# Graph attention on one core: probabilities turned in 32x32 blocks and moved by DMAs, values as the stationary operand

### Which function is being tuned?

```python
q, k, v = ((x @ W).reshape(8, 1354, 256) for W in (Wq, Wk, Wv))   # a plain reshape of (1354, 2048)
a = einsum('hnd,hmd->hnm', q, k) * 256 ** -0.5
a = a + adj + adj
mask = adj == 0.0
a = softmax(where(mask, -1000000.0, a), axis=-1)
a = where(mask, 0.0, a)
out = einsum('hnm,hmd->hnd', a, v).transpose(1, 0, 2).reshape(1354, 2048)
y = layernorm(x + out @ Wout)
```

### What does the change do?

Rows of a head are taken in five groups of 2, 2, 2, 2 and 3 tiles. A tile holds four runs of 32 rows, taken from four places of its group. ScalarE divides the probabilities by the softmax's sum. VectorE turns each 32x32 block; 16 DMAs per group then move the blocks to their partitions. The values, not projected, are the stationary operand, and the product of a group (256 or 330 columns) is turned as it comes out. It is split again, multiplied by the output weights and added to a turned accumulator. V is projected with the nodes as rows. The edges are masked once during the projections, stored in HBM, and streamed tile by tile into three buffers in each head. At the end the accumulator is turned back by TensorE, x is added and the rows normalised. Loops are unrolled.

```diff
@@ groups @@
+GROUPS = 5
+FIRST = tuple(2 * P * j for j in range(GROUPS))
+TOGETHER = (2, 2, 2, 2, 3)
+WIDE = tuple(SQ * t for t in TOGETHER)
+COLS = tuple(min(4 * w, N - f) for w, f in zip(WIDE, FIRST))
+HALVES = ((0, 6), (6, TILES))
@@ sync @@
+            def shuffle(g):
+                j = g % GROUPS
+                src = turned[g % 2][:, 0:BLOCKS * WIDE[j]].rearrange("p (b w) -> p b w", w=WIDE[j])
+                dst = pt_lo_t[g % 2][:, :, :].bitcast(FP32)
...
+                for a in range(4):
+                    w = min(WIDE[j], COLS[j] - a * WIDE[j])
+                    for q in range(4):
+                        nb = len(range(q, BLOCKS, 4))
+                        sp.dma_start(dst[SQ * q:SQ * q + SQ, 0:nb, a * WIDE[j]:a * WIDE[j] + w],
+                                     src[SQ * a:SQ * a + SQ, q:BLOCKS:4, 0:w]).then_inc(moved[g % 2], 16)
+            for i in range(H * TILES):
...
+                    sp.wait_ge(biased, i + 1)
+                    sp.dma_start(edge[b][:, :], escr[(i + EDGES) % TILES, :, :]).then_inc(e_loaded[b], 16)
+                if s == TOGETHER[j] - 1:
+                    sp.wait_ge(blocked, i + 1)
+                    shuffle(GROUPS * h + j)
@@ scalar @@
+            def normalise(i):
+                b = i % 2
+                act.wait_ge(rden_ready, i + 1)
+                nc.scalar.activation(prob[b][:, 0:N], prob[b][:, 0:N], ACT.Copy, scale=rden[:, b:b + 1]
+                                     ).then_inc(normed, 1)
+            def high(g, half):
...
+                act.wait_ge(moved[g % 2], SHUFFLE * (g // 2 + 1))
...
+                nc.scalar.activation(pt_hi_t[:, k0:k1, 0:c], pt_lo_t[g % 2][:, k0:k1, 0:c].bitcast(FP32), ACT.Copy
+                                     ).then_inc(pt_hi, 1)
+            for i in range(H * TILES):
+                h, t = i // TILES, i % TILES
+                g = GROUPS * h + t // 2 - 3
+                if t in (3, 4):
+                    values_high(h, t - 3)
+                if t % 2 == 0 and t >= 2 and g >= 0:
+                    product_high(g)
+                if t == TILES - 1 and h < H - 1:
+                    for c in range(3):
+                        split_k(h + 1, c)
+                exp(i)
+                if t % 2 == 0 and t >= 2 and g + 1 >= 0:
+                    high(g + 1, 1)
+                normalise(i)
+                if t % 2 == 1 and g + 2 >= 0 and t > 0:
+                    high(g + 2, 0) if t >= 1 else None
@@ vector @@
+            def turn_blocks(i):
...
+                dve.wait_ge(normed, i + 1)
...
+                nc.vector.transpose(dst[:, :, SQ * s:SQ * s + SQ],
+                                    prob[i % 2][:, :].rearrange("p (b w) -> p b w", w=SQ)).then_inc(blocked, 1)
+            for i in range(H * TILES):
+                h, t = i // TILES, i % TILES
+                g = GROUPS * h + t // 2 - 3
+                if t % 2 == 0 and t >= 2 and g >= 0:
+                    product_low(g)
+                bias(i)
+                if t == TILES - 1 and h < H - 1:
+                    for c in range(3):
+                        split_k(h + 1, c)
+                if t % 2 == 0 and t >= 2 and g >= 0:
+                    add(g)
+                denominator(i)
+                if t % 2 == 0 and t >= 2 and g + 1 >= 0:
+                    low(g + 1, 1)
+                turn_blocks(i)
+                if t % 2 == 1 and g + 2 >= 0:
+                    low(g + 2, 0)
@@ tensor @@
+            def attend(g, k0, k1):
...
+                for k in range(k0, k1):
...
+                            pe.wait_ge(pt_lo, 2 * g + half + 1)
+                    rows = min(P, N - k * P)
+                    high, low = (p[0:rows, k, 0:c] for p in (pt_hi_t, pt_lo_t[g % 2]))
+                    for d in range(DC):
+                        for n, (a, p) in enumerate(((0, high), (0, low), (1, high))):
+                            last = nc.tensor.matmul(o_ps[:, d, 0:c], v2[a][0:rows, k, d * P:(d + 1) * P], p,
+                                                    start=k == 0 and n == 0, stop=k == TILES - 1 and n == 2)
...
+            def project(g):
+                h, c = g // GROUPS, COLS[g % GROUPS]
+                pe.wait_ge(o_lo, g + 1)
...
+                for e in range(DC):
+                    for n, (d, (a, b)) in enumerate((d, ab) for d in range(DC) for ab in TERMS):
+                        last = nc.tensor.matmul(y_ps[:, e, 0:c], wo2[a][:, d, e * P:(e + 1) * P], o2[b][:, d, 0:c],
+                                                start=n == 0, stop=n == 5)
+                last.then_inc(y_done, 1)
+            for i in range(H * TILES):
+                h, t = i // TILES, i % TILES
+                g = GROUPS * h + t // 2 - 3
+                scores(i)
+                if t >= 2 and t % 2 == 0:
+                    if g >= 0:
+                        project(g)
+                    if g + 1 >= 0:
+                        attend(g + 1, 0, 6 if t < TILES - 1 else 4)
+                elif t >= 2 and g + 1 >= 0:
+                    attend(g + 1, 6, TILES)
+                elif t < 2 and h > 0:
+                    attend(GROUPS * h - 2, (4, 8)[t], (8, TILES)[t])
```

More of the change, by code:

```diff
@@ L36 @@
 CG = 4
-GROUPS = 3 * DC * C // CG
-USES = GROUPS // 2
+SQ = 32
+BLOCKS = -(-N // SQ)
+NB = BLOCKS * SQ
+QK_SETS = 2 * DC * C // CG
+USES = QK_SETS // 2
 EARLY_X = -(-WIN // P)
@@ L99, in program @@
     rstd = keep.put("rstd", [P, TILES], FP32)
-    r = Region(4 * DC * C * D * 4)
-    wk2 = [r.put(f"wk_{s}", [P, DC, C * D], F32R) for s in ("hi", "lo")]
+    r = Region(LANDS * C * D * 4)
+    land = [r.put(f"land{b}", [P, C * D], FP32) for b in range(LANDS)]
+    r.again()
+    edge = [r.put(f"edge{b}", [P, N], FP32) for b in range(EDGES)]
+    kraw = r.put("kraw", [P, DC, N], FP32)
+    mark = r.next - r.start
+    q2 = [[r.put(f"q_{s}{b}", [P, DC, P], F32R) for s in ("hi", "lo")] for b in range(2)]
@@ new lines, in program @@
+    r.again(mark)
+    absent = r.put("absent", [P, N], BF16)
+    r = Region(2 * 10848 + 2 * BLOCKS * WIDE[-1] * 4 + 2 * NB * 4)
+    wk2 = [r.put(f"wk_{s}", [P, DC, C * D], F32R) for s in ("hi", "lo")]
+    wq2 = [r.put(f"wq_{s}", [P, DC, C * D], F32R) for s in ("hi", "lo")]
+    r.again()
+    k2 = [r.put(f"k_{s}", [P, DC, N], F32R) for s in ("hi", "lo")]
+    turned = [r.put(f"turned{b}", [P, BLOCKS * WIDE[-1]], FP32) for b in range(2)]
+    prob = [r.put(f"prob{b}", [P, NB], FP32) for b in range(2)]
@@ new lines, in program @@
+    pt_lo_1 = r.put("pt_lo1", [P, TILES, MOST], F32R)
+    v2 = [r.put(f"v_{s}", [P, TILES, D], F32R) for s in ("hi", "lo")]
+    o2 = [r.put(f"o_{s}", [P, DC, MOST], F32R) for s in ("hi", "lo")]
+    r = Region(BUFS * WIN * C * 4)
+    out_buf = [r.put(f"out_buf{i}", [P, WIN * C], FP32) for i in range(BUFS)]
+    r.again(2 * WIN * C * 4)
+    xraw = r.put("xraw", [P, TILES, D], FP32)
+    r.again()
+    qraw = r.put("qraw", [P, DC, NP], FP32)
+    vraw = r.put("vraw", [P, TILES, D], FP32)
+    mark = r.next - r.start
@@ L111, in program @@
+    pt_lo_0 = r.put("pt_lo0", [P, TILES, MOST], F32R)
+    wo2 = [r.put(f"wo_{s}", [P, DC, D], F32R) for s in ("hi", "lo")]
     wo_raw = r.put("wo_raw", [P, DC, D], FP32)
[L112 to L116, removed]
+    r.again(mark)
+    v_out = [r.put(f"v_out{b}", [P, C * D], FP32) for b in range(2)]
@@ L117, in program @@
     r.again()
[L118 to L139, removed]
+    z = r.put("z", [P, TILES, D], FP32)
+    xrow = r.put("xrow", [P, TILES, D], FP32)
@@ new lines, in _ @@
+            n = SPILLS - 4
+            for t in range(TILES):
+                s = t % 2
+                rows = min(P, N - t * P)
+                sp.wait_ge(set_free[s], V_USE[t] + 1)
+                sp.dma_start(vscr[t * P * C:(t * P + rows) * C, :].rearrange("(p c) d -> p (c d)", c=C),
+                             v_out[s][0:rows, :]).then_inc(v_spilled[s], 16)
+                if t < TILES - n:
+                    store_edges(n + t - 1)
+                    load_edges(n + t)
+                if t == TILES - n:
+                    store_edges(TILES - 1)
+                if t == 2:
+                    spilled_all(sp)
+                    sp.dma_start(kraw[:, :, :], kscr[:, :, 0:N]).then_inc(k_loaded, 16)
+                    sp.wait_ge(pads_done, 2)
+                    sp.dma_start(qraw[:, :, 0:N], qscr[:, :, 0:N]).then_inc(q_loaded, 16)
@@ new lines, in split_v, with split_wo @@
+            def split_v(h, half):
+                k0, k1 = HALVES[half]
+                pool.wait_ge(v_hi, 2 * h + half + 1)
+                nc.gpsimd.tensor_tensor(v2[1][:, k0:k1, :], vraw[:, k0:k1, :], v2[0][:, k0:k1, :].bitcast(FP32),
+                                        ALU.subtract).then_inc(v_lo, 1)
+            def split_wo(h):
+                pool.wait_ge(wo_loaded, 16 * (h + 1))
+                if h > 0:
+                    pool.wait_ge(y_done, GROUPS * h)
+                for c in range(DC):
+                    nc.gpsimd.tensor_tensor(wo2[0][:, c, :], wo_raw[:, c, :],
```

(126 more changed lines are left out.)

687 lines of the change are left out of this document (310 added, 377 removed).

### What did one profiled run look like?

How to read it: one execution, slowest core, us unless ns; L and a number is a source line. 1 busy time by engine, 2 the same in 40 slices (tenths; PEclk the granted TensorE clock), 3 DMA queues, 4 the chain that set the end, 5 groups by cost and what they waited for, 6 DMA issues and landing times.

```text
span 1022.9 us, 15153 instructions
## 1 busy us (share of the span) xinstructions
PE 1008.8 (99%) x5902; PEld 901.1 (88%) x5902; DVE 551.5 (54%) x881; ACT 386.9 (38%) x455; POOL 162.5 (16%) x207
## 2 busy tenths in 40 slices
PE   7999999999999999999999999999999999999997
PEld 6999999988888888888888888888888898889886
DVE  5300001699875557555665566556655665566556
ACT  4333334433353335333533343334333443344332
POOL 0000000422221121112111211121112111211110
PEclk9999999999999999999999999999999999999999
DMA  8534476780130013001300120012001200100001
GB/s 295 222 154 208 181 308 248 294 268 6 55 119 0 0 55 119 0 0 54 114 5 0 54 103 15 0 54 91 27 0 54 82 37 0 54 0 0 0 0 54
DMA packets 16881, 85.21 MB, mean 83 GB/s; under 512 B 1286, under 2 KB 6042, under 8 KB 14052
## 3 DMA queue, kind: packets, MB, share of 16 engines
q1 hardware_dynamic: 16868, 85.05, 22.3%
HBM read 50.38 MB, written 34.66 MB: 83 GB/s over the span
## 4 chain that ended last, share of the span: by engine, by line
PE 97%; DVE 1%; DMA 1%; issue 0%; ACT 0%; SPq 0%; POOL 0%; POOLq 0%
PE ps L649 32%; PE ps L667 21%; PE ps L635 18%; PE ps L669 11%; PE ps L657 10%; PE ps L692 6%; DMA land<-in_wk 1%; DVE acc L550 0%; DVE acc L533 0%; ACT pt_hi L403 0%; DVE wk_lo L466 0%; ACT wk_hi L359 0%; DVE stats L539 0%; SPq L225 0%; POOL acc L290 0%
## 5 line engine op out<-in xcount | busy, mean ns | idle before, releaser
L667 PE MATMUL ps<-v,pt_hi 128*128 128x512 f32 (+1 forms) x968 | 346.6, 399 | 0.0
L403 ACT ACTIVATE pt_hi<-ps 128x1408 fp32r<-128x1408 f32 x88 | 118.5, 1347 | 406.7 <-PE ps L657 406.7
L669 PE MATMUL ps<-v,pt_lo 128*128 128x256 f32 (+1 forms) x968 | 270.6, 280 | 0.0
L509 DVE CUSTOM_DVE_ANT_0 prob<-ps,edge,floor 128x1354 f32<-128x1354 f32 x88 | 143.0, 1625 | 159.6 <-issue 159.6
L667 PEld LDWEIGHTS ps<-v,pt_hi 128*128 128x128 f32 (+1 forms) x968 | 177.5, 183 | 41.0
L649 PE MATMUL ps<-k_lo,q_hi 128*128 128x512 f32 x528 | 194.6, 369 | 0.0
L649 PE MATMUL ps<-k_hi,q_hi 128*128 128x512 f32 x528 | 194.3, 368 | 0.0
L649 PE MATMUL ps<-k_hi,q_lo 128*128 128x512 f32 x528 | 193.9, 367 | 0.0
L516 DVE TENSOR_TENSOR pt_lo<-ps,pt_hi 128x1408 fp32r<-128x1408 f32 x88 | 142.9, 1624 | 74.6 <-ACT pt_hi L403 74.6
L669 PEld LDWEIGHTS ps<-v,pt_lo 128*128 128x128 f32 (+1 forms) x968 | 179.0, 185 | 0.0
L317 POOL TENSOR_TENSOR q_hi<-qraw,zeros 128x256 fp32r<-128x256 f32 x88 | 70.7, 804 | 632.8 <-PE ps L649 632.8
(11 more groups left out here) (73 smaller groups left out, 1004.9 us busy)
## 6 DMA issues: line engine op xcount, KB each, us to landing
kraw<-k_spill SPq DMA_DIRECT2D x8, 1354.0 KB, 6.1
qraw<-q_spill SPq DMA_DIRECT2D x8, 1354.0 KB, 6.0
vraw<-v_spill SPq DMA_DIRECT2D x8, 1354.0 KB, 6.0
k_spill<-out_buf SPq DMA_DIRECT2D x4, 1804.0 KB, 5.7
v_spill<-out_buf SPq DMA_DIRECT2D x4, 1804.0 KB, 5.7
q_spill<-out_buf SPq DMA_DIRECT2D x4, 1804.0 KB, 5.7
edge<-in_adj SPq DMA_DIRECT2D x10, 677.0 KB, 10.6
k_spill<-out_buf SPq DMA_DIRECT2D x2, 1808.0 KB, 9.2
```

Source lines behind the costliest of these rows:

```text
L403: nc.scalar.activation(pt2[b][0][:, :], ptp, ACT.Copy).then_inc(pt_hi, 1)
L509: nc.vector.tensor_tensor_reduce(out=prob[b][:, 0:N], in0=score, in1=edge[t][:, :], scale=2.0, scalar=floor[:, t:t + 1], op0=ALU.add, op1= ...
L667: nc.tensor.matmul(pv[b][0:rows, :], hi, v2[:, k, :, :].rearrange("p i n -> p (i n)"), start=k == 0, stop=False)
L669: last = nc.tensor.matmul(pv[b][0:rows, 0:D], lo, v2[:, k, 0, :], start=False, stop=k == TILES - 1)
```

### How fast was the old version?

| | |
|---|---|
| time, median of 3 | 1025.43 us |
| span of the profiled execution | 1022.9 us |
| PE busy | 1008.8 us (99%) |
| DVE busy | 551.5 us (54%) |
| ACT busy | 386.9 us (38%) |
| POOL busy | 162.5 us (16%) |
| DMA moved | 85.21 MB, mean 83 GB/s |
| one load of k, q or v of a head, issue to landing | 6.0 to 6.1 us |

### What happened to the run time?

The kernel now needs 10.6% more time.

The changed kernel takes 1133.31 us (median of 4 runs, 1130.35 to 1135.75) against 1025.0: a ratio of 1.1059, 95% interval 1.1035 to 1.1083. It is slower by 108 us, and 3 us above the top of the predicted range.

What follows compares the result with a forecast made beforehand. TensorE was taken to bound the kernel, 97% of the chain. 1025 - 102 (transposes) + 85 (gaps in heads) + 31 (first scores and last group) = 1039; with a few us for late moves, 1045 us, range 985 to 1130.

Steps and rivals of the forecast that it cites:

- its sum of 1039: Whole kernel: 1025 less 102 for transposes, plus 85 for gaps in the heads and 31 for both ends of attention.
- about 923 us would remain: Whole kernel: time left if only removing the 102 us of transposes counted, with the other matmuls keeping theirs.
- Transposes removed, 102 us, and all other matmuls as before: TensorE in attention: 102 us of transposes go; product, scores and projection by output weights keep about their columns.
- The input projections keep their time: Before attention: the input projections were claimed to keep their columns, with no added time counted.
- Gaps in which TensorE waits for the loop, 10.5 us per head, 85 in all: Each pair of tiles: 9.0 us of VectorE and ScalarE steps against 7.2 of TensorE work, gap 1.85; three-tile group about 4.5.
- 11 for the first scores: Start of attention: the first scores have no product to hide the softmax behind, about 11 us.
- The last group, 20 us: End of attention: the last group waits for its whole way, about 20 us more.
- A few us for moves and edges, and a range open above for a full queue: DMA queue: some 5,500 packets per group and 60 MB of streamed edges; a few us added, range reaching up to 1130.
- The other side, 955 us if VectorE's steps overlapped,: Heads: VectorE's steps overlap TensorE's, gaps vanish, only missing transposes and the ends count, about 955 us; faster overall got 0.36.

### Why was the prediction wrong?

It forecast slower, and the mechanism was right: the projection of the product waits for a row of steps on VectorE and ScalarE that is longer than TensorE's other work. The time, 1133 us, is 94 us above its sum of 1039. The step that failed first of all is that TensorE's other matmuls keep their time, so that without the transposes "about 923 us would remain". They took 57 us longer, most of it because the granted clock fell behind the new waits.

The main cause of the slowdown is the loop of waits. TensorE stood idle 98.6 us for the product's low half. With the product split ahead of normalising and the block transposes, and nothing else changed, that wait was 3.1 us and the kernel took 1059.5 us instead of 1133.3. That one order is worth 74 of the 108 us.

The two profiled executions, 1022.9 and 1128.5 us, tell where the missing time lies: they are 106 us apart, and the sum had 14. Of the 92 us between, attention begins 24 us later, from there on TensorE's matmuls take 57 us longer than counted, and its waits are 11 us longer.

Point by point:

- *Transposes removed, 102 us, and all other matmuls as before.* The transposes are gone. But from the first scores on TensorE was busy for 824.4 us before, which leaves 722 without them, and is busy for 779 now; in a middle head it is 95.9 us where 103.0 less an eighth of 102 leaves 90.2. The clock was left out: the granted clock was 1.00 before, and is 0.95 on the mean in that head and 0.94 over the 862 us of attention, which I estimate to be worth up to 6% of them, 52 us. With matmuls whose result nobody reads put into the waits, the clock of a middle head was 1.00 again and its own matmuls took 90.3 us, as the sum had it. The kernel came down by 17.5 us only, to 1115.9, because the loop still sets a pair of tiles at 19.2 us.
- *The input projections keep their time.* They did not. Each tile of masked edges was stored soon after its own load, so that the sync engine waited for load and mask, and K and Q were loaded in front of V's spills: both held V's spills back in the one queue; TensorE waited 16.0 us for V's buffer, and attention began at 215.7 us instead of 191.9. Another order of the same bytes took 22.6 us off (1110.7).
- *Gaps in which TensorE waits for the loop, 10.5 us per head, 85 in all.* Right in kind, and the steps have the durations that were taken from the nearest rows (block transposes 1.61 us against 1.6). The addition slipped: a gap of 1.85 us for four groups and of 4.5 after the three-tile group make 11.9. TensorE idled 12.5 us in a middle head, in five waits with the longest at 4.4. From the first scores to the last it idled 111 us, where 85 and 11 for the first scores were counted: 15 more.
- *The last group, 20 us.* After the last scores TensorE is idle for 22 of 50.5 us; the kernel before had 6.6 us without it at its end, so 4 to 5 us less than counted. The longest idle piece, 9.8 us, waits for the last group's moves, whose issue takes 10.6 us and in part runs beside TensorE's work.
- *A few us for moves and edges, and a range open above for a full queue.* The queue was busy 67.6%, but the reason was wrong. With a tenth of the blocks moved, and with nearly no edges streamed, the time stayed at 1135.5 and 1131.4 us. Traffic cost nothing that shows in the heads of this kernel.

*The other side, 955 us if VectorE's steps overlapped,* was a fair rival in kind. With the order repaired a pair of tiles takes 17.2 us instead of 19.2. But then the moves' issue shows, 0.66 us for each of 16 one after another: with order and start repaired and the queries loaded in two parts (which alone gained nothing) the kernel took 1041.8 us, with six of the moves issued by GpSimd besides 1022.4, level with the kernel before (0.9994, 0.9972 to 1.0016). No version tried clearly beats it.

### What carries over to other kernels?

When work leaves the bottleneck engine, follow one round of the loop that it leaves behind: the steps that must follow one another, in the order of each engine's program, against the work that the bottleneck has meanwhile. Here a short step (0.7 us) placed behind two long ones cost 74 us. Ask also what the waits do to the bottleneck's clock: here its matmuls took 57 us longer. Look also at what shares an in-order queue with the new transfers, and price many small DMAs by the number of issues as well as by their bytes.

### What did the runs show of the hardware?

Issuing a DMA on the sync engine costs about the same for one block per row and for 10 or 11: 16 moves of the same group took 11.06 us with one and 11.32 with all, and over the last six heads 10.0 to 11.1 against 10.6 to 12.1. The Trainium skill states in "DMA: Bandwidth & Descriptors", section "Anatomy of one DMA — SWDGE (gpsimd) path", that many descriptors can be emitted before their number adds to the cost; it says so of GpSimd's path, and the two numbers, on the sync engine's, agree. On GpSimd six took 3.69 us, 0.62 each. With ten moves on GpSimd the six left on the sync engine took 7.8 us in one group, so 0.66 us each is no constant. On ScalarE the instructions behind the issues wait for them: eight issues held its queue for 6.6 us, and the exponential began after that.

The small packets can be priced by difference. Between the changed kernel and the one with few blocks there are 149,760 packets and 40.56 MB less, and 16 x (67.6% of 1128.5 us - 47.8% of 1133.7 us) = 3,536 us less of queue engine time: 23.6 ns for a packet of 271 bytes on the mean, 11.5 bytes per ns. In the kernel before, 85.05 MB in 22.3% of 16 x 1022.9 us make 23.3 bytes per ns. So these packets, from SBUF to SBUF, moved at half the rate of the larger ones, which went to and from HBM.

Waits of some microseconds were enough to bring the granted clock down to its 1.2 GHz level for matmuls behind them, but not each time. Behind two waits of 2.2 us, one pair of tiles apart, it stayed at the 2.4 GHz level once, and projection and product took 6.0 us; the other time its mean was 0.57 over the next 4 us, and they took 7.5. Why it fell behind one and not behind the other is not shown. With the waits filled with matmuls it was 1.00 throughout a middle head.
